# A two-part store of the s2 row, moved ahead in batch 0: a graph attention and graph convolution kernel

## The chip, the cores and the metric

The kernel runs on one core of a Trainium2 chip. The metric is the device time of one execution in microseconds (us). Engines are called by the names that the profile uses: PE is TensorE, DVE is VectorE, ACT is ScalarE, POOL is GpSimd, SP is SyncE, which only issues DMAs.

## The reference

There are 8 batches of x, each 1024 nodes by 256 features, and one 1024 x 1024 adjacency matrix of zeros and ones. Two layers follow each other; each adds its result to its input and normalises the rows.

```
h = x W                                   # 1024 x 256
s1, s2 = h a1, h a2                       # one number per node each
e[i,j] = leaky_relu(s1[i] + s2[j]) * adj[i,j]
att = softmax(e, over j)
x = layernorm(x + elu(att h + beta h))
norm_adj = adj scaled by 1/sqrt(degree) on both sides
out = layernorm(x + norm_adj (x weight) + bias)
```

The row s2[j] is what the change is about. Each score row i needs the whole of s2, on every one of the 128 partitions, while s2 is computed with one node per partition.

## The kernel before, in words

A batch is cut into 8 tiles of 128 nodes. Each engine runs a list of steps written out by hand: step n = 8 b + t works on tile t of batch b, with parts of the tiles ahead and behind. fp32 matrices are split into two rounded parts (hi and lo), and each product is made of three matmuls.

For a tile, ACT makes z = s2 + s1[i] (make_z, L575), DVE applies the leaky slope (leaky_of, L790), the mask and the row maximum (mask_and_max, L799), ACT the exponential (exp_of, L582), DVE adds the beta term and takes the reciprocal (scale_prob, L777). PE transposes the result (transpose_prob, L1005), ACT and DVE split it (round_pt L589, rest_of_pt L811), and PE multiplies it with h (attend, L968). make_z runs three tiles ahead of the tile that PE multiplies, so the first make_z of batch b + 1 comes in step t = 5 of batch b. The second layer runs alongside (accumulate, L1012, and times_w1), and the last part of a batch's output is finished during the next batch.

In steps t = 0 to 3 of batch b, PE also makes h of batch b + 1, two tiles a step (make_h). For each of these tiles DVE copies the two columns s1 and s2 from PSUM into `s12` (rest_of_h, L746, which raises `s_ready`). For batch 1 this is done before batch 0 runs, in steps n = -3 to -1.

The row s2 gets to all partitions by way of memory: SP stores the column `s12[:, b % 2, :, 1]` (128 partitions by 8 tiles, single fp32 numbers) into `s2_rows_d[b % 2]`, 4 KB in all, and then loads that row into `s2b` on all 128 partitions, 512 KB (broadcast_s2, L283 and L287). There is one buffer `s2b`, so the load waits for two things: that the store has landed (`s2_stored`), and that ACT has made z of the last tile of the batch before (`z_ready`). Batch 0 gets its row through PE instead, with no DMA.

All DMAs are issued by SP in one written order, and a wait holds everything behind it. In round_(b) the order is: load_xT(b + 1, 2), reload_x, load_xT(b + 1, 3), load_xT(b + 2, 0), load_xT(b + 2, 1), broadcast_s2(b + 1), then the stores of the output of batch b - 1 and reloads of x. load_xT waits until PE has made h of an earlier pair of tiles (`h_done`). In batch 0 SP loads the adjacency matrix and its transpose in blocks of 512 KB, each of which waits for its buffer: adjT block 7 waits until block 3 has been split, adj blocks 5 to 7 until the adjT block that stood in their place has been split. broadcast_s2(1) comes after all of these. adjT block 7 is rounded by DVE in step n = 1 (round_adjT, L724).

Of the kernel before, what the change touches and what calls it, by code (L numbers as in the profile page):

```python
# [39 lines left out]
T = N // P  # L40
# [13 lines left out]
def build(nc, x, xT, adj, adjT, W0, a, beta, W1, bias, out):  # L54
    s2_rows_d = nc.dram_tensor("s2_rows_d", (2, T, P), F32).ap()
    with ExitStack() as ctx:
        def sb(name, shape, dt=F32):
            return ctx.enter_context(nc.sbuf_tensor(name, shape, dt))
# [4 lines left out]
        def sem(name):  # L63
            return ctx.enter_context(nc.semaphore(name))
# [32 lines left out]
        s12 = sb("s12", [P, 2, T, 2])  # L97
# [60 lines left out]
        s_ready, s2row_done, s2b_ready = sem("s_ready"), sem("s2row_done"), sem("s2b_ready")  # L158
        s2_stored, s2b_in = sem("s2_stored"), sem("s2b_in")
# [27 lines left out]
        def batch_live(b):  # L187
            return 0 <= b < B
# [12 lines left out]
        def early_raw(b, q):  # L201

            if b == 1 and q < 2:
                return xT_sb[:, q, :, :]
            s = T + 2 * q if b == 0 else 2 * q
            return x1[:, s:s + 2, :]
# [9 lines left out]
        def adjT_raw(k):  # L216

            if k == T // 2:
                return x1[:, T:T + 4, :].rearrange("p s d -> p (s d)")
            return adj_sb[:, k + T // 2 if k < T // 2 else k, :]  # L220
# [5 lines left out]
        def slot(u, t, shift=0):  # L226

            return (T * u + t + shift) % XS
# [15 lines left out]
        def last_pair(b, q):  # L244

            return b * PAIRS + q == B * PAIRS - 1
# [4 lines left out]
        @block.sync  # L251
        def _(sp):
            def load_xT(b, q):
                m = b * PAIRS + q
                sp.wait_ge(h_done, 2 * (m - 1))
                sp.dma_start(xT_sb[:, q % 2, :, :], xT[m]).then_inc(xT_in[q % 2], 16)

            def load_early(b, q):
                sp.dma_start(early_raw(b, q), xT[b * PAIRS + q]).then_inc(early_in[b][q], 16)

            def load_x(b, u, q):
                s = slot(u, 2 * q)
                sp.dma_start(x1[:, s:s + 2, :], x[b * PAIRS + q]).then_inc(x_in[s // 2], 16)

            def load_adj(t):
                if t == 4:
                    sp.wait_ge(adjT_split[0], 1)
                elif t > 4:
                    sp.wait_ge(adjT_split[t], 1)
                sp.dma_start(adj_sb[:, t, :], adj[t]).then_inc(adj_in[t], 16)  # L270

            def load_adjT(k):
                if k == 4:
                    sp.wait_ge(early_split[0][0], 1)
                    sp.wait_ge(early_split[0][1], 1)
                elif k > 4:
                    sp.wait_ge(adjT_split[k - 4], 1)
                sp.dma_start(adjT_raw(k), adjT[k]).then_inc(adjT_in[k], 16)

            def broadcast_s2(b):  # L280

                sp.wait_ge(s_ready, (b + 1) * T)
                sp.dma_start(s2_rows_d[b % 2].rearrange("m p -> p m"), s12[:, b % 2, :, 1],  # L283
                             allow_slow_non_contiguous=True).then_inc(s2_stored, 16)
                sp.wait_ge(s2_stored, b * 16)
                sp.wait_ge(z_ready, b * T)
                sp.dma_start(s2b[:, :], s2_rows_d[b % 2:b % 2 + 1].rearrange("o m p -> o (m p)").to_broadcast([P, N])  # L287
                             ).then_inc(s2b_in, 16)

            def store_out(c, q):  # L290
                s = slot(c % 2, 2 * q)
                sp.wait_ge(result_ready, c * PAIRS + q + 3)
                if last_pair(c, q):
                    sp.wait_ge(last_result_ready, 1)
                sp.dma_start(out[c * PAIRS + q], x1[:, s:s + 2, :]).then_inc(out_done[s // 2], 16)

            def reload_x(b, q):
                if 2 <= b < B:
                    sp.wait_ge(out_done[slot(b % 2, 2 * q) // 2], b // 2 * 16)
                    load_x(b, b % 2, q)  # L300

            def round_(b):

                if batch_live(b + 1):
                    load_xT(b + 1, 2)
                reload_x(b, 3)
                if batch_live(b + 1):
                    load_xT(b + 1, 3)
                for q in range(2):
                    if batch_live(b + 2):  # L310
                        load_xT(b + 2, q)
                if batch_live(b + 1):
                    broadcast_s2(b + 1)
                store_out(b - 1, 0)
                store_out(b - 1, 1)
                reload_x(b + 1, 0)
                store_out(b - 1, 2)
                reload_x(b + 1, 1)
                reload_x(b + 1, 2)
                store_out(b - 1, 3)  # L320

            load_early(0, 0)
            sp.dma_start(a_row, a).then_inc(a_in, 16)
            sp.dma_start(w0_raw, W0).then_inc(w0_in, 16)
            load_early(0, 2)
            load_early(0, 1)
            load_early(1, 3)
            load_early(1, 0)
            load_early(1, 2)
            load_early(0, 3)  # L330
            sp.dma_start(beta_bc[:, :], beta.to_broadcast([P, 1])).then_inc(beta_in, 16)
            load_early(1, 1)
            load_adj(1)
            sp.dma_start(w1_raw, W1).then_inc(w1_in, 16)
            load_adjT(0)
            load_adjT(2)
            load_adjT(1)
            load_adj(3)
            load_adj(0)
            load_adjT(4)  # L340
            load_xT(2, 0)
            load_adjT(5)
            load_adj(2)
            sp.wait_ge(deg_done[0], 1)
            load_x(0, 0, 0)
            sp.wait_ge(early_split[1][3], 1)
            load_x(0, 0, 3)
            sp.wait_ge(early_split[1][2], 1)
            load_x(0, 0, 2)
            load_x(0, 0, 1)  # L350
            load_adjT(3)
            load_adjT(6)
            load_adj(4)
            load_adjT(7)
            load_xT(2, 1)
            load_adj(5)
            sp.dma_start(bias_bc[:, :], bias.to_broadcast([P, D])).then_inc(bias_in, 16)
            load_adj(6)
            load_adj(7)
            broadcast_s2(1)  # L360
            sp.wait_ge(adjT_checked, T)
            sp.wait_ge(deg_done[7], 1)
            for q in range(PAIRS):
                load_x(1, 1, q)
            for b in range(1, B + 1):
                round_(b)
            for s in range(XS // 2):
                sp.wait_ge(out_done[s], 16 * (B // 2))
# [788 lines left out]
```

## Time and profile before

| | |
|---|---|
| median of 3 runs | 532.68 us (530.24 to 533.6) |
| profiled execution | 530.92 us, its span 529.1 us |
| busy: PE, DVE, ACT, POOL | 476.5, 465.0, 413.5, 387.8 us (90%, 88%, 78%, 73%) |
| waits of ACT for the broadcast of s2 | 11.9 us in 6 waits, the longest 3.8 |
| idle time of PE ahead of its transposes | 22.0 us |

The span runs from the first to the last instruction that the profile shows; the execution's own time lies 1.8 us above it. An idle engine costs time only where the next thing on the path waits for it, so the busy shares alone don't tell which of the four nearly full engines sets the end.

### The profile page before, as it was taken

Reading aid. Unit: us, or ns where it says so; the run is one execution under the profiler, and the core shown is the slowest. Engines: PE = TensorE matmul, PEld = TensorE weight load, DVE = VectorE, ACT = ScalarE, POOL = GpSimd, SP = SyncE. Lnnn points to the kernel's source line nnn. Section 1 sums busy time; section 2 is a strip of 40 time slices with the busy share of each in tenths; the row PEclk is TensorE's granted clock in tenths of the full one; section 3 lists DMA queues with packets and bytes.
Section 4 is the critical chain, followed back from the end, with each engine's and each line's share of the span. In section 5 each row is a group of like instructions: output and inputs, shape, how many; then the busy total and the mean of one; then the engine's idle time right before and its main releaser. Section 6 shows DMA issues by size and latency. Waiting matters only on the chain.

```text
span 529.1 us, 10366 instructions
## 1 busy us (share of the span) xinstructions
PE 476.5 (90%) x3358; PEld 435.7 (82%) x3358; DVE 465.0 (88%) x1290; ACT 413.5 (78%) x771; POOL 387.8 (73%) x526
## 2 busy tenths in 40 slices
PE   5756897999899999999999998999999998999963
PEld 4755786999898998989898898979898898889943
DVE  5999976999898989999899998999899988999636
ACT  4868866898689868897789967888789967997642
POOL 4455763986599767996699766997699767877653
PEclk9969998999999999999999999999999999999988
DMA  8671212011132111311122111321232011300112
GB/s 282 273 280 50 81 42 79 21 42 21 61 99 82 42 34 68 109 53 22 61 100 81 41 46 57 99 61 22 61 100 81 2 28 73 101 2 1 40 41 80
DMA packets 25049, 38.61 MB, mean 73 GB/s; under 512 B 9377, under 2 KB 9505, under 8 KB 24994
## 3 DMA queue, kind: packets, MB, share of 16 engines
q1 hardware_dynamic: 24994, 37.92, 22.4%
q8 instruction: 29, 0.48, 0.5%
q14 instruction: 26, 0.21, 0.2%
HBM read 29.49 MB, written 8.42 MB: 72 GB/s over the span
## 4 chain that ended last, share of the span: by engine, by line
DVE 30%; PE 22%; DMA 18%; POOL 11%; ACT 9%; issue 8%; SPq 1%; POOLq 0%; ACTq 0%; DVEq 0%
PE bank_att L968 10%; DMA s_rows_d<-s 8%; DMA s2b<-s_rows_d 6%; PE bank_acc L1012 5%; DVE score L799 5%; DVE pt_lo L811 4%; DVE score L790 4%; PE bank_mix L968 3%; PE bank_pt L1005 3%; DMA xT_sb<-xT_d 3%; ACT score L575 3%; POOL elu L417 2%; POOL xs_lo L387 2%; DVE gt_lo L754 2%; POOL x1s_lo L421 2%
## 5 line engine op out<-in xcount | busy, mean ns | idle before, releaser
L968 PE MATMUL bank_att<-h_hi,pt_hi 128*128 128x256 f32 x512 | 147.0, 287 | 11.6 <-DVE pt_lo L811 8.5
L968 PE MATMUL bank_att<-h_lo,pt_hi 128*128 128x256 f32 x512 | 144.9, 283 | 0.0
L968 PE MATMUL bank_att<-h_hi,pt_lo 128*128 128x256 f32 x512 | 144.9, 283 | 0.0
L968 PEld LDWEIGHTS bank_att<-h_hi,pt_hi 128*128 128x128 f32 x512 | 97.2, 190 | 23.4 <-DVE elu L820 10.4
L968 PEld LDWEIGHTS bank_att<-h_lo,pt_hi 128*128 128x128 f32 x512 | 97.3, 190 | 1.5
L968 PEld LDWEIGHTS bank_att<-h_hi,pt_lo 128*128 128x128 f32 x512 | 97.3, 190 | 0.0
L790 DVE SCALAR_TENSOR_TENSOR score<-score 128x1024 f32<-128x1024 f32 x64 | 82.3, 1287 | 13.5 <-ACT score L575 13.3
L421 POOL TENSOR_TENSOR x1s_lo<-elu,x1s_hi 128x256 fp32r<-128x256 f32 x64 | 66.1, 1032 | 35.1 <-ACT x1s_hi L600 29.7
L1005 PE MATMUL bank_pt<-ident,score 128*128 128x128 f32 x512 | 68.9, 277 | 22.0 <-DVE score L777 20.9
L811 DVE TENSOR_TENSOR pt_lo<-bank_pt,pt_hi 128x512 fp32r<-128x512 f32 x128 | 82.1, 680 | 3.6 <-ACT pt_hi L589 2.0
L575 ACT ACTIVATE score<-s2b,s 128x1024 f32<-128x1024 f32 x64 | 73.6, 1149 | 12.0 <-DMA s2b<-s_rows_d 11.9
L1012 PE MATMUL bank_acc<-adjT_hi,x1s_hi 128*128 128x512 f32 x256 | 78.0, 420 | 3.9 <-POOL x1s_lo L421 3.9
L614 ACT ACTIVATE elu<-bank_att,per_row 128x256 f32<-128x256 f32 x64 | 30.3, 474 | 64.4 <-PE bank_att L968 40.1
L1005 PEld LDWEIGHTS bank_pt<-ident,score 128*128 128x128 f32 x512 | 57.2, 141 | 26.3 <-DVE score L777 24.1
L589 ACT ACTIVATE pt_hi<-bank_pt 128x512 fp32r<-128x512 f32 x128 | 72.0, 594 | 8.7 <-PE bank_pt L1005 4.9
L799 DVE CUSTOM_DVE_ANT_0 score<-score,adj_sb 128x1024 f32<-128x1024 f32 x64 | 77.7, 1213 | 0.1
L582 ACT ACTIVATE score<-score,per_row 128x1024 f32<-128x1024 f32 x64 | 73.3, 1145 | 0.0
L1012 PE MATMUL bank_acc<-adjT_hi,x1s_lo 128*128 128x512 f32 x256 | 72.7, 401 | 0.0
L453 POOL TENSOR_TENSOR x<-x,elu 128x256 f32<-128x256 f32 x64 | 47.4, 740 | 32.0 <-DVE elu L820 32.0
L417 POOL TENSOR_TENSOR elu<-x,dis 128x256 f32<-128x256 f32 x64 | 65.1, 1017 | 7.1 <-ACT x L630 4.6
L1012 PEld LDWEIGHTS bank_acc<-adjT_hi,x1s_lo 128*128 128x128 f32 x256 | 48.9, 191 | 12.0
L1012 PEld LDWEIGHTS bank_acc<-adjT_hi,x1s_hi 128*128 128x128 f32 x256 | 43.8, 191 | 10.9 <-POOL x1s_lo L421 4.8
(156 smaller groups left out, 1115.9 us busy)
## 6 DMA issues: line engine op xcount, KB each, us to landing
x<-x_d SPq DMA_DIRECT2D x32, 256.0 KB, 2.8
out_d<-x SPq DMA_DIRECT2D x32, 256.0 KB, 2.0
xT_sb<-xT_d SPq DMA_DIRECT2D x26, 256.0 KB, 2.7
adj_sb<-adj_d SPq DMA_DIRECT2D x8, 512.0 KB, 4.8
adj_sb<-adjT_d SPq DMA_DIRECT2D x7, 512.0 KB, 5.3
s2b<-s_rows_d SPq DMA_DIRECT2D x7, 512.0 KB, 4.3
x<-xT_d SPq DMA_DIRECT2D x6, 256.0 KB, 4.0
x<-adjT_d SPq DMA_DIRECT2D x1, 512.0 KB, 11.0
```

Source lines behind the costliest of these rows:

```text
L417: pool.tensor_tensor(elu[:, :], x1[:, s, :], dis[:, k:k + 1].to_broadcast([P, D]), ALU.mult).then_inc(x1s_done, 1)
L421: pool.tensor_tensor(x1s_lo[:, t % 2, :], elu[:, :], x1s_hi[:, t % 2, :].bitcast(F32), ALU.subtract).then_inc(x1s_split, 1)
L453: pool.tensor_tensor(x1[:, s, :], x1[:, s, :], elu[:, :], ALU.subtract).then_inc(r_done, 1)
L575: nc.scalar.activation(score[:, m % ZR, :], s2b[:, :], ACT.Identity, bias=s12[:, m // T % 2, m % T, 0:1]).then_inc(z_ready, 1)
L582: nc.scalar.activation(z, z, ACT.Exp, bias=neg_max[:, k:k + 1], accum_out=row_sum[:, k:k + 1]).then_inc(exp_done, 1)
L589: nc.scalar.activation(pt_hi[:, 4 * i:4 * i + 4, :], bank_pt[i][:, :].rearrange("p (k q) -> p k q", k=4), ACT.Copy).then_inc(pt_rounded, 1)
L790: dve.scalar_tensor_tensor(out=z, in0=z, scalar=SLOPE, in1=z, op0=ALU.mult, op1=ALU.max).then_inc(leaky_done, 1)
L799: dve.tensor_tensor_reduce(out=z, in0=z, in1=adj_sb[:, m % T, :], scale=1.0, scalar=-3.4e38, op0=ALU.mult, op1=ALU.max, accum_out=row_max[ ...
L811: dve.tensor_tensor(pt_lo[:, 4 * i:4 * i + 4, :], bank_pt[i][:, :].rearrange("p (k q) -> p k q", k=4), pt_hi[:, 4 * i:4 * i + 4, :].bitcas ...
L968: mm = pe.matmul(bank, lhs[l](p), rhs[r](p), start=first and j == 0, stop=last and j == len(passes) - 1, skip_group_check=skip)
L1005: mm = pe.transpose(bank_pt[i][:, j * P:(j + 1) * P], score[:, (n + 1) % ZR, k * P:(k + 1) * P], ident[:, :])
L1012: mm = pe.matmul(bank_acc[2 * i + c][:, :], l[:, par, c * P:(c + 1) * P], r[:, k, i * HALF:(i + 1) * HALF], start=first and k == 0, stop=l ...
```

## The change

The store of s2 becomes a function of its own, which takes a range of tiles and waits only for the s2 of those tiles. In rounds 1 and later it is called twice, for tiles 0 to 5 between the two loads load_xT(b + 2, 0) and load_xT(b + 2, 1), and for tiles 6 and 7 where the whole store was. In batch 0 both calls stand after adj block 4 and ahead of adjT block 7, so ahead of xT pair 1 of batch 2, adj blocks 5 to 7 and the bias as well; the broadcast stays where it was. The semaphore of the stores counts 32 a batch instead of 16. What is computed, and all work of the other engines, is the same.

```diff
+            def store_s2(b, first, last):
+
+                sp.wait_ge(s_ready, b * T + last)
+                sp.dma_start(s2_rows_d[b % 2, first:last].rearrange("m p -> p m"), s12[:, b % 2, first:last, 1],
+                             allow_slow_non_contiguous=True).then_inc(s2_stored, 16)
+
             def broadcast_s2(b):
 
-                sp.wait_ge(s_ready, (b + 1) * T)
-                sp.dma_start(s2_rows_d[b % 2].rearrange("m p -> p m"), s12[:, b % 2, :, 1],
-                             allow_slow_non_contiguous=True).then_inc(s2_stored, 16)
-                sp.wait_ge(s2_stored, b * 16)
+                sp.wait_ge(s2_stored, b * 32)
                 sp.wait_ge(z_ready, b * T)
...
-                for q in range(2):
-                    if batch_live(b + 2):
-                        load_xT(b + 2, q)
+                if batch_live(b + 2):
+                    load_xT(b + 2, 0)
                 if batch_live(b + 1):
+                    store_s2(b + 1, 0, 6)
+                if batch_live(b + 2):
+                    load_xT(b + 2, 1)
+                if batch_live(b + 1):
+                    store_s2(b + 1, 6, T)
                     broadcast_s2(b + 1)
...
             load_adj(4)
+            store_s2(1, 0, 6)
+            store_s2(1, 6, T)
             load_adjT(7)
             load_xT(2, 1)
             load_adj(5)
```

## Rows read from the trace of the kernel before

**Rows 1.** Chain that ended last, whole span: shares by engine and line.

```profile
PE bank_att L968 10%; DMA s_rows_d<-s 8%; DMA s2b<-s_rows_d 6%; PE bank_acc L1012 5%; DVE score L799 5%; DVE pt_lo L811 4%; DVE score L790 4%; PE bank_mix L968 3%; PE bank_pt L1005 3%; DMA xT_sb<-xT_d 3%; ACT score L575 3%; POOL elu L417 2%; POOL xs_lo L387 2%; DVE gt_lo L754 2%; POOL x1s_lo L421 2%
```

**Rows 2.** Timeline of SP's DMA issues: start, duration of the issue (us), line, out<-in.

```profile
31.94 0.43 SPq L270 DMA_DIRECT2D adj_sb<-adj_d  x1
35.99 0.33 SPq L278 DMA_DIRECT2D adj_sb<-adjT_d  x1
...
62.80 0.43 SPq L283 DMA_DIRECT2D s_rows_d<-s  x1
73.67 0.34 SPq L287 DMA_DIRECT2D s2b<-s_rows_d  x1
...
123.78 0.38 SPq L283 DMA_DIRECT2D s_rows_d<-s  x1
136.03 0.33 SPq L287 DMA_DIRECT2D s2b<-s_rows_d  x1
...
255.14 0.33 SPq L287 DMA_DIRECT2D s2b<-s_rows_d  x1
...
302.59 0.38 SPq L283 DMA_DIRECT2D s_rows_d<-s  x1
312.32 0.33 SPq L287 DMA_DIRECT2D s2b<-s_rows_d  x1
...
362.86 0.38 SPq L283 DMA_DIRECT2D s_rows_d<-s  x1
...
421.57 0.38 SPq L283 DMA_DIRECT2D s_rows_d<-s  x1
```

**Rows 3.** Busy by window; last three columns: granted clock, DMA share, GB/s.

```profile
305.00:312.00 7.00, 7.00 (x54) 6.63 (x53) 6.19 (x15) 5.12 (x9) 4.09 (x7) 1.00 0.01 2
```

**Rows 4.** Timeline of ACT: start, duration (us); in brackets idle before, and releaser.

```profile
67.80 1.15 ACT L575 ACTIVATE score<-s2b,s 128x1024 f32<-128x1024 f32 x1
...
79.11 1.15 ACT L575 ACTIVATE score<-s2b,s 128x1024 f32<-128x1024 f32 x1 [3.78 <-DMA s2b<-s_rows_d]
...
129.71 1.15 ACT L575 ACTIVATE score<-s2b,s 128x1024 f32<-128x1024 f32 x1
...
139.97 1.15 ACT L575 ACTIVATE score<-s2b,s 128x1024 f32<-128x1024 f32 x1 [2.16 <-DMA s2b<-s_rows_d]
...
255.40 0.47 ACT L614 ACTIVATE elu<-bank_att,per_row 128x256 f32<-128x256 f32 x1 [3.25 <-remote]
```

**Rows 5.** Waits of PE and of ACT, 120 to 450 us: total, times, longest.

```profile
PE bank_pt L1005 <- DVE score L777: 6.7, 6, 1.6
...
ACT score L575 <- DMA s2b<-s_rows_d: 8.1, 5, 2.2
```

**Rows 6.** Timeline of PE: the first transposes of a tile (columns as in rows 4).

```profile
65.65 1.09 PE L1005 MATMUL bank_pt<-ident,score 128*128 128x128 f32 x8 [0.68 <-DVE score L777]
...
73.06 1.09 PE L1005 MATMUL bank_pt<-ident,score 128*128 128x128 f32 x8 [0.67 <-issue]
...
83.33 1.09 PE L1005 MATMUL bank_pt<-ident,score 128*128 128x128 f32 x8 [3.52 <-DVE score L777]
...
92.02 1.09 PE L1005 MATMUL bank_pt<-ident,score 128*128 128x128 f32 x8
...
322.26 1.09 PE L1005 MATMUL bank_pt<-ident,score 128*128 128x128 f32 x8 [1.62 <-DVE score L777]
...
381.41 1.09 PE L1005 MATMUL bank_pt<-ident,score 128*128 128x128 f32 x8 [0.54 <-DVE score L777]
```

**Rows 7.** Timeline of DVE (columns as in rows 4).

```profile
32.28 0.15 DVE L746 COPY s<-bank_acc 128x2 f32<-128x2 f32 x1
...
48.72 0.68 DVE L724 CAST adjT_hi<-adj_sb 128x1024 fp32r<-128x1024 f32 x1
...
116.62 0.15 DVE L746 COPY s<-bank_mix 128x2 f32<-128x2 f32 x1
```

**Rows 8.** Busy by window in batch 0 (columns as in rows 3).

```profile
85.00:87.00 2.00, 2.00 (x7) 1.54 (x6) 1.21 (x3) 1.63 (x3) 1.43 (x2) 0.50 0.38 144
```

## The prediction

> **What bounds the kernel now.** I read the chain of waits first. The store of the s2 row and its broadcast are on the path that sets the end [rows 1]: 8% and 6% of the span. No engine works in those two steps, so something must be standing still. SyncE's issue times say where [rows 2]. Seven times, once per batch from batch 0 to 6, the store of the next batch's row goes out and the broadcast follows when it has landed: 62.80 to 73.67, 123.78 to 136.03, 302.59 to 312.32. These three take 10.9, 12.2 and 9.7 us for 4 KB, most of it after the DMA engines are done: from 305 to 312 their share is 0.01 [rows 3].
>
> The reader of the broadcast is ScalarE's first make_z of the next batch. It stands still 3.78 us in batch 0 and 2.16 us in batch 1 [rows 4], 8.1 us in five stands from 120 to 450 [rows 5]. TensorE pays one link later: its transposes wait for the tile that comes out of that z, 3.52 us in batch 0 [rows 6], 6.7 us in six waits in batches 1 to 6 [rows 5]. Is that idle time paid in full? From the store of batch 4 to that of batch 5 is 60.27 us, and TensorE stood 1.62 us in it; from batch 5 to batch 6 is 58.71 us, with 0.54 us [rows 2, 6]. Idle differs by 1.08, the period by 1.56: yes, at least one for one.
>
> **The change, part by part.**
>
> *Batch 0: the store moves ahead of adjT block 7.* SyncE has issued adj block 4 at 32.37 (31.94 and 0.43 [rows 2]); the last s2 copy of batch 1 ends at 32.43 [rows 7]. Both new waits thus pass at once, the issues cost 2 x 0.38 us, and adjT block 7 waits for its own buffer until 35.99 anyway [rows 2]. Nothing more queues on SyncE. The broadcast then waits only for the last reader of the old row, make_z of tile 7, which ends at 68.95 [rows 4], and adj block 7 is issued before, at 62.8. So the broadcast goes at 69.0 instead of 73.67. It took 5.4 us to reach ScalarE (73.67 to 79.11), so it lands at 74.4; ScalarE is free at 75.33. The wait of 3.78 goes. TensorE's two tiles around it took 10.27 and 8.69 us (73.06 to 83.33 to 92.02), against 7.41 for the tile before (65.65 to 73.06) [rows 6]. The second is long because the idle took the granted clock down: 0.50 from 85 to 87 [rows 8], the lower of its two levels (1.2 for 2.4 GHz). Gain: 2.86 + 1.28 = **4.1 us**. From below: nothing, if the blocks put back cost as much (next); from above, the whole of ScalarE's 3.78 plus the clock's 1.28, 5.1.
>
> *What is put back: adjT block 7, xT pair 1 of batch 2, and what follows.* Only block 7 is needed soon: VectorE rounds it at 48.72, with no idle time ahead [rows 7]. The stores' packets stand behind adj block 4 and start at about 35.5 by an estimate (32.4 plus some 3 us for the blocks ahead in the rings, each as large as the broadcast, which lands in 3.9); a whole store issued then and taking 9.7 to 12.2 us lands at 45.2 to 47.7. If block 7 lands freely, its cover is ten microseconds; if it is held until the stores have landed, 1 to 3.5 us. Cost taken: 0; kept for the range: up to 2 us.
>
> That it is held has one witness. In batch 3 ScalarE stood 3.25 us for something that is no engine, and went on at 255.40, 0.26 us after the store's landing let the broadcast out at 255.14 [rows 2, 4]. The Trainium skill, DMA: Bandwidth & Descriptors, section "Queues, rings and completion order", has this as a rule: a DMA's semaphore increment lands only after every earlier write of that DMA engine, whatever the queue. The witness agrees. By the rule, block 7 counts as there only at 45 to 48, which leaves the sum as it is and makes the second rival below possible.
>
> *Batches 1 to 6: six tiles early, two late.* Part one waits for the s2 copy of tile 5, in batch 1 at 116.62 + 0.15 [rows 7], 7.0 us before the whole store's 123.78. Its issue falls between two xT loads that wait on TensorE's own progress, so nobody behind it on SyncE is held. Part two goes where the whole store went, at 123.78. When must it have landed? ScalarE is free at 137.81 (139.97 less 2.16); the broadcast takes 3.9 us here and 5.4 in batch 0; so by 132.4 to 133.9, that is 8.6 to 10.1 us after its issue. The other condition, the old row's last reader, is met at 130.86 [rows 4], ahead of that. The question of the case is therefore: does a quarter of the elements land a few microseconds sooner than all of them? No row has a store of another size in 4-byte pieces. The bounds are a quarter of the whole store from below (2.4 to 3.1 us) and the whole store from above (9.7 to 12.2). I take the lower half, say 3 to 6 us: the time lies behind 1,024 separate 4-byte writes, and a cost of 9 to 12 ns for each (9.7 to 12.2 us over 1,024) is what makes this store longer than anything of its bytes. Part one, with 768 of them, by that price lands 7.3 to 9.1 us after 116.8, so at 124 to 126, and holds part two little. Then the broadcast goes at 130.9, lands by 136.3, and the waits of ScalarE (8.1 us) go. TensorE gets back what it stood: **6.7 us**; bounds 0 and 8.1. It is enough that part two is faster by some 20% to get nearly all of it.
>
> *Sum:* 4.1 + 6.7 = 10.8 us. The profiled execution took 530.92 (span 529.1), so 520.1. It is 1.8 below the median of the runs, 532.68; from the median the sum is 521.9. I take 521.0. This case's own range: 518 to 524.5.
>
> **Rivals.**
>
> *Landing takes the same time whatever the size.* If most of the 10 us is one confirmation, or the writes of different rows of s2 proceed side by side, part two lands as late as the whole store did. Then batches 1 to 6 stay, and only batch 0 gains 4.1: 526.8 (528.6 from the median). For it: the engines move nothing for seven of the ten microseconds. Against: that time is two to three times what the broadcast takes for its 512 KB (3.9 and 5.4 us). The same page of the Trainium skill, section "Anatomy of one DMA", calls the fixed part of a DMA constant in size and mostly the target memory's receipt, some 2 us; its rule on small transfers is to join them. By that rule splitting gains nothing in batches 1 to 6. The 9.7 us [rows 2] are far above its figure, so the rest needs another source. Chance 0.24.
>
> *The two parts land one after the other, each at the full price.* Part one, out at 116.8, lands by 126.5 to 129; part two's writes, let go only then, need 9 to 10 more: 136 to 139 against 136.03 now. The middle of that, 1.5 us, in six batches is 9. In batch 0 both start at about 35.5 and end at 55 to 59; block 7 is held until then and VectorE stands 6 to 10 us at 48.72, against a gain of 4.1: net 4. Together 13 more: 544. It decides from the point where part two lands over 12.3 us after its issue. For it: ScalarE's stand in batch 3. Against: writes of one DMA already overlap, 1,024 in 10 us. Chance 0.10.
>
> *Partly.* Part two lands 9 to 10 us after its issue, or the freed waits turn into others: VectorE and GpSimd also run in the chain, and ScalarE's 3.25 us may recur elsewhere. Half of the 6.7 is had: 523.5 to 526. Chance 0.08.
>
> **How the numbers follow.** The forecast has 0.58. The range reaches from 517.5, a little more than the upper bounds of both terms allow for (5.1 + 8.1 from 530.9), over the size-independent landing, to 529.5: the slower rival (0.10) is left out and some 0.06 at the edges. A measurement of this kernel can tell about 1% from no change (5.3 us; its three runs differ by 3.4). Faster by over 1%: the forecast, half of "partly" and a sixth of the size-independent case, 0.66. Within 1%: the rest of those, 0.24. Slower: 0.10.
>
> **What would show it.** In the profile after: ScalarE's waits for the broadcast fall from 11.9 us (3.78 and 8.1) to under 1; the broadcast is issued some 7 us after part two and just behind make_z of the last tile; TensorE's long waits at the batch turns are gone and the clock stays up from 80 to 90; the round of block 7 on VectorE comes at 48 to 49 with no idle ahead. If part two to broadcast is still 9 to 12 us in batches 1 to 6, the price per element is wrong. If VectorE stands ahead of 49, the blocks put back were not covered. The forecast fails most simply if the landing hangs on the number of writes to one row, which the split leaves as it was.

## The result and the profile after

The changed kernel took 540.72 us (median of 4 runs, 539.38 to 545.15) against 532.96 us before: a ratio of 1.017, interval 1.010 to 1.024. It is 1.7% slower, where 521.0 us was forecast, and outside the predicted range. The profiled execution took 539.38 us with a span of 537.6 us, 8.5 us more than before.

The time was first won, then lost. SP's DMA issues in the changed kernel (start, duration of the issue, line, out<-in; L283 is the store, L290 the broadcast) answer to [rows 2]:

```profile
31.90 1.64 SPq L283 DMA_DIRECT2D s_rows_d<-s  x2
35.61 0.34 SPq L278 DMA_DIRECT2D adj_sb<-adjT_d  x1
...
68.98 0.33 SPq L290 DMA_DIRECT2D s2b<-s_rows_d  x1
...
111.46 0.38 SPq L283 DMA_DIRECT2D s_rows_d<-s  x1
115.47 0.33 SPq L256 DMA_DIRECT2D xT_sb<-xT_d  x1
118.44 0.38 SPq L283 DMA_DIRECT2D s_rows_d<-s  x1
131.48 0.33 SPq L290 DMA_DIRECT2D s2b<-s_rows_d  x1
...
425.51 7.36 SPq L283 DMA_DIRECT2D s_rows_d<-s  x2
441.35 0.33 SPq L290 DMA_DIRECT2D s2b<-s_rows_d  x1
```

In batch 0 the broadcast goes at 68.98 instead of 73.67, as forecast. At 118.44, where batch 1's whole store stood at 123.78, the kernel is 5.3 us ahead. But part two, a quarter of the elements, keeps the broadcast waiting 13.0 us, where the whole store took 12.2. In batches 1 to 5 this time is 12.3 to 14.1 us. Only in batch 6, where there is no xT load between the parts, is it 8.9 us (the second store of the pair is issued at 432.49, 0.38 before the pair ends).

The waits of PE and ACT from 118 to 460 us (total, times, longest), which answer to [rows 5]:

```profile
PE bank_pt L1014 <- DVE score L786: 17.0, 5, 4.1
PE bank_att L977 <- DVE pt_lo L820: 2.1, 6, 0.4
...
ACT score L584 <- DMA s2b<-s_rows_d: 19.9, 6, 4.7
```

The 6.7 us of PE's stands that were to go became 17.0. And the stands cost more than their length. PE's timeline around the ends of batches 1 and 5 (start, duration, in brackets the idle before), and busy time by window with the granted clock in the third column from the end:

```profile
86.69 1.09 PE L1014 MATMUL bank_pt<-ident,score 128*128 128x128 f32 x8
...
129.29 1.03 PE L1014 MATMUL bank_pt<-ident,score 128*128 128x128 f32 x8
...
131.10 1.10 PE L1021 MATMUL bank_acc<-adjT_hi,x1s_lo 128*128 128x512 f32 x4
...
140.02 1.97 PE L1014 MATMUL bank_pt<-ident,score 128*128 128x128 f32 x8 [3.57 <-DVE score L786]
...
143.33 1.10 PE L1021 MATMUL bank_acc<-adjT_hi,x1s_lo 128*128 128x512 f32 x4
...
391.34 1.11 PE L1014 MATMUL bank_pt<-ident,score 128*128 128x128 f32 x8 [2.49 <-DVE score L786]
...
393.95 1.90 PE L1021 MATMUL bank_acc<-adjT_hi,x1s_lo 128*128 128x512 f32 x4
```

```profile
140.00:142.00 2.00, 1.98 (x9) 1.98 (x10) 1.82 (x6) 1.26 (x3) 1.77 (x4) 0.50 0.04 8
142.00:144.00 2.00, 2.00 (x7) 1.55 (x7) 1.84 (x4) 1.97 (x4) 1.66 (x3) 0.72 0.00 0
...
393.00:395.00 2.00, 2.00 (x6) 1.54 (x6) 2.00 (x5) 2.00 (x5) 1.90 (x4) 0.50 0.02 7
```

The row at 86.69 answers to 92.02 of [rows 6]: batch 0's gain is 5.3 us, and the clock stays up there. After the stand of 3.57 us the clock is at its lower level (0.50 from 140 to 142). The same work, from the transposes to the end of the last of these matmuls, takes 2.9 us from 129.29 and 4.4 us from 140.02, so 1.5 us go to the clock. Four of the five stands are followed by the lower clock. After those of 3.97 and 4.12 us it costs about 2.3 us each. After that of 2.49 us the transposes still run at full speed (1.11 us) and the clock falls right behind them, to 0.50 from 393 to 395, which costs 1.5 us. Only after the stand of 2.85 us does it stay up.

The account for batches 1 to 6: stands 17.0 against 7.5 us in the same window before (one short wait more than in [rows 5]), so 9.5 more; the clock about 7.7 in the four places; PE's waits for the split of the transposed tile (pt_lo) fall from 4.9 to 2.1 us, which gives 2.8 back. Together that is 14.4. Measured: 8.5 us lost in all and 5.3 won in batch 0, so 13.8.

Where did part two's time go? The DMA engines in these windows (last three columns: granted clock, DMA share, GB/s):

```profile
116.00:117.00 1.00, 1.00 (x7) 0.86 (x6) 1.00 (x4) 1.00 (x3) 0.00 (x0) 1.00 0.33 66
117.00:119.00 2.00, 2.00 (x15) 1.74 (x14) 2.00 (x8) 2.00 (x4) 1.82 (x3) 1.00 0.00 0
119.00:125.00 6.00, 6.00 (x46) 5.65 (x45) 4.81 (x13) 4.00 (x9) 4.09 (x6) 1.00 0.17 36
125.00:131.00 6.00, 6.00 (x49) 5.83 (x48) 5.96 (x20) 4.40 (x9) 3.87 (x8) 1.00 0.03 1
```

The xT block of 256 KB, issued at 115.47 behind part one, moves a quarter of its bytes from 116 to 117, then nothing for two microseconds, then the rest in a trickle of 36 GB/s until 125. Part two stands behind it and shares that trickle. After 125 next to nothing moves, and the landing still takes 6.5 us. The block put back in batch 0 shows the same holding. The issues of adjT block 7, before (33 to 50 us) and after (35.5 to 50 us), with the time to landing last:

```profile
adj_sb<-adjT_d SPq DMA_DIRECT2D x1, 512.0 KB, 3.1
```

```profile
adj_sb<-adjT_d SPq DMA_DIRECT2D x1, 512.0 KB, 12.5
```

The bytes themselves came late: 31 GB/s from 38 to 46 us, which is about 250 KB, and 261 GB/s from 46 to 48, some 520 KB, for this block and the xT block of 256 KB behind it. Block 7 landed at 48.1, and DVE takes it at 48.67 with no idle ahead:

```profile
48.67 0.68 DVE L733 CAST adjT_hi<-adj_sb 128x1024 fp32r<-128x1024 f32 x1
```

### The profile page after: what moved, and what is told of

The parts are those of the page before. It is cut to its first block, busy times and chain, and to the rows that moved or that the text cites. A ratio compares the mean times of both kernels' runs of the same rounds, so it can differ in the third digit from the quotient of the medians.

```text
span 537.6 us, 10373 instructions
## 1 busy us (share of the span) xinstructions
PE 480.4 (89%) x3358; PEld 441.4 (82%) x3358; DVE 466.1 (87%) x1290; ACT 413.8 (77%) x771; POOL 389.7 (72%) x526
## 4 chain that ended last, share of the span: by engine, by line
PE 30%; DVE 26%; DMA 18%; ACT 10%; POOL 8%; issue 6%; SPq 0%; POOLq 0%; ACTq 0%; DVEq 0%
DMA s_rows_d<-s 12%; PE bank_att L977 11%; PE bank_acc L1021 8%; PE bank_pt L1014 5%; DVE pt_lo L820 5%; DMA s2b<-s_rows_d 4%; PE bank_mix L977 4%; DVE score L799 3%; DVE score L808 3%; DVE gt_lo L763 3%; ACT score L584 2%; ACT pt_hi L598 2%; PE bank_acc L977 2%; POOL elu L426 1%; POOL x1s_lo L430 1%
## 5 line engine op out<-in xcount | busy, mean ns | idle before, releaser
L430 POOL TENSOR_TENSOR x1s_lo<-elu,x1s_hi 128x256 fp32r<-128x256 f32 x64 | 67.8, 1059 | 43.4 <-ACT x1s_hi L609 38.2
L1014 PE MATMUL bank_pt<-ident,score 128*128 128x128 f32 x512 | 71.6, 284 | 29.0 <-DVE score L786 28.3
L584 ACT ACTIVATE score<-s2b,s 128x1024 f32<-128x1024 f32 x64 | 73.6, 1149 | 19.9 <-DMA s2b<-s_rows_d 19.9
L1014 PEld LDWEIGHTS bank_pt<-ident,score 128*128 128x128 f32 x512 | 59.6, 145 | 33.0 <-DVE score L786 31.3
L1021 PE MATMUL bank_acc<-adjT_hi,x1s_hi 128*128 128x512 f32 x256 | 80.2, 430 | 3.9 <-POOL x1s_lo L430 3.9
L426 POOL TENSOR_TENSOR elu<-x,dis 128x256 f32<-128x256 f32 x64 | 61.8, 966 | 6.1 <-ACT x L639 3.0
L1021 PEld LDWEIGHTS bank_acc<-adjT_hi,x1s_hi 128*128 128x128 f32 x256 | 45.3, 198 | 11.0 <-POOL x1s_lo L430 4.8
```

What stands on the lines that cost most here:

```text
L426: pool.tensor_tensor(elu[:, :], x1[:, s, :], dis[:, k:k + 1].to_broadcast([P, D]), ALU.mult).then_inc(x1s_done, 1)
L430: pool.tensor_tensor(x1s_lo[:, t % 2, :], elu[:, :], x1s_hi[:, t % 2, :].bitcast(F32), ALU.subtract).then_inc(x1s_split, 1)
L584: nc.scalar.activation(score[:, m % ZR, :], s2b[:, :], ACT.Identity, bias=s12[:, m // T % 2, m % T, 0:1]).then_inc(z_ready, 1)
L1014: mm = pe.transpose(bank_pt[i][:, j * P:(j + 1) * P], score[:, (n + 1) % ZR, k * P:(k + 1) * P], ident[:, :])
L1021: mm = pe.matmul(bank_acc[2 * i + c][:, :], l[:, par, c * P:(c + 1) * P], r[:, k, i * HALF:(i + 1) * HALF], start=first and k == 0, stop=l ...
```

## Experiments

The runs were made on three chips, none known to be that of the first comparison. Each is compared with the kernel before on its own chip, which took 519.4 to 523.7 us there. Runs given without a ratio are single executions.

**Batch 0 alone.** The rounds have the whole store again, behind both xT loads:

```
 in round_(b):  load_xT(b + 2, 0); load_xT(b + 2, 1); store_s2(b + 1, 0, T); broadcast_s2(b + 1)
```

> Only batch 0 has the change: its store goes out in two parts ahead of adjT block 7; in rounds 1 and later the store is whole again and stands behind both xT loads. Both theories: the trace of the changed kernel shows batch 0 some 5.3 us shorter (the transposes that came at 92.02 come at 86.69) and the later batches longer. If the two parts of the change are independent of each other, this kernel is 5.3 us faster than the kernel before, about 527.7 (ratio 0.990), and adjT block 7 still lands just before VectorE needs it.

Measured: 516.22 against 520.26 us, ratio 0.992 (0.989 to 0.994). The gain, 4.0 us, is of the expected kind and a little smaller.

**The rounds alone.** Batch 0 as before, the split in the rounds:

> Only rounds 1 and later have the change (six tiles early, two late, an xT load between them); batch 0 has the whole store where it was before. If the parts are independent: 5.3 us slower than the changed kernel, about 546 (ratio 1.025), with ScalarE waiting 3 to 4.7 us for the broadcast in batches 1 to 5 as in the changed kernel.

Measured: 522.17 us, ratio 1.005 (1.002 to 1.008). Slower, as expected in sign, but by 1.9 us and not by 13. ACT waits 6.5 us in all for the broadcast, of which 2.6 in batch 0, where the store is whole, and 1.8 at most in the rounds. Part two to broadcast is 9.8 to 11.4 us in batches 1 to 5, in batch 1 so:

```profile
120.47 0.38 SPq L283 DMA_DIRECT2D s_rows_d<-s  x1
130.30 0.33 SPq L290 DMA_DIRECT2D s2b<-s_rows_d  x1
```

**The xT load behind the broadcast.** The changed kernel, and:

```diff
-                if batch_live(b + 2):
-                    load_xT(b + 2, 1)
                 if batch_live(b + 1):
                     store_s2(b + 1, 6, T)
                     broadcast_s2(b + 1)
+                if batch_live(b + 2):
+                    load_xT(b + 2, 1)
```

> The changed kernel with one difference: the load of xT pair 1 no longer stands between the two parts of the store but behind the broadcast. Theory 'held': the packets of anything that follows a store of 4-byte pieces in the same rings are held back until those pieces have landed, so the xT block was slow and part two came behind it; part two by itself still needs the 8.9 us that batch 6 of the changed kernel shows, where no xT load stands between. Then part two to broadcast is 8 to 9.5 us in all batches, ScalarE's waits for the broadcast fall to under 1 us each, and the time is 520 to 524. Theory 'per element' (the price is that of each 4-byte piece, and only the xT block was in the way): part two to broadcast is about 7 us, set by make_z of the last tile, and the time is 519 to 521. If the xT block is not the cause, part two to broadcast stays at 12 to 14 us and the time at 540.

Measured: 515.96 us, ratio 0.990 (0.987 to 0.993). SP's issues of batch 1 (the second store at 114.09 + 6.98 = 121.07):

```profile
114.09 7.36 SPq L283 DMA_DIRECT2D s_rows_d<-s  x2
128.70 0.33 SPq L290 DMA_DIRECT2D s2b<-s_rows_d  x1
```

Part two to broadcast is 7.6 us here and 7.6 to 7.8 in five batches of six (9.2 in batch 3), against 9.8 to 11.4 with the xT block between, on the same chip. It is the landing that sets it, as make_z of the last tile had ended 0.5 us or more before each broadcast. That lies between what 'per element' and 'held' allowed. ACT's waits for the broadcast are gone. So the xT block is what makes the split slower than the whole store. Most of part two's time remains, however, which speaks against 'per element'. Against batch 0 alone on this chip, 516.22 us, the split in the rounds gains nothing clear of noise.

**Two tiles alone.** Only tiles 6 and 7 are stored from round 1 on, and a 512-byte store (`mark_d`) behind the wait shows the landing. All kernels with this mark also wait at the start for the constant that it stores:

> The kernel before, but from round 1 on only tiles 6 and 7 of s2 are stored (256 pieces of 4 bytes, no part one; tiles 0 to 5 keep the values of batch 1, so that much of the computation is left out). Behind the wait for the landing stands a 512-byte store, whose issue shows when the part landed, whatever make_z does. Theory 'per element': it is issued 3 to 4.5 us after the part. Theory 'held' with a landing that hardly depends on the size: 7 to 9 us. In the kernel before the whole store took 9.6 to 12.2 us.

```profile
122.56 0.38 SPq L290 DMA_DIRECT2D s_rows_d<-s  x1
130.21 0.24 SPq L293 DMA_DIRECT2D mark_d<-ident  x1
```

7.6 to 8.0 us in the six batches. A store of a quarter of the elements, with no part one ahead of it, takes nearly as long as the whole one, which on this chip (batch 0 alone, its later batches) takes 8.3 to 10.6. The price per element, on which the forecast rested, is refuted. In batch 0 this kernel stores the whole s2 twice, into different rows, one store right behind the other: both had landed 11.5 us after the first was issued, so 2,048 pieces take little longer than 1,024.

**The change again.**

> The changed kernel itself, once more, beside the kernel before on the same chip. The two parts run singly gave -4.3 us (batch 0) and +2.5 us (rounds) on a chip where the kernel before took 520.26 us. If they add up, this comes out 1 to 3 us faster than before on such a chip, and only on a chip where the store lands as slowly as in the first two traces (9.6 to 12.2 us whole, 12.3 to 14.1 us from part two to broadcast) is it 7 to 8 us slower.

Measured on a second chip: 520.49 against 519.4 us, ratio 1.002 (0.999 to 1.004). Part two to broadcast is 9.7 to 10.8 us with the xT block between, and ACT waits 4.3 us in all, 1.2 at most. The gain of 1 to 3 us that was expected did not come: here the loss of the rounds takes back what batch 0 wins.

**32-byte pieces.** Each partition's eight values side by side in memory, make_z with a stride of eight:

```diff
-                sp.dma_start(s2_rows_d[b % 2].rearrange("m p -> p m"), s12[:, b % 2, :, 1], ...)
+                sp.dma_start(s2_rows_d[b % 2], s12_cols[:, b % 2, 1, :])
```

> The kernel before with another layout of s2 and no split: each partition's eight s2 values lie side by side, so the store is 128 pieces of 32 bytes instead of 1,024 of 4 bytes, the row in memory is ordered by partition and then tile, and make_z reads the broadcast row with a stride of eight. Theory 'pieces' (the landing hangs on the 4-byte pieces, in all or on one line of memory): the store lands in 2 to 4 us, the broadcast is set by make_z of the last tile (7.1 to 7.3 us after the store), ScalarE's waits for it go in all seven batches, and the time falls by 5 to 11 us if make_z still takes 1.15 us. Theory 'confirmation' (a store to memory with 128 rows takes 7 to 8 us to be confirmed whatever its pieces): the broadcast comes 8 to 10 us after the store as before and the time stays. If the stride makes make_z slower by 0.5 us or more, 64 times, some of the gain is lost, visible in the duration of make_z.

Measured: 552.43 us, ratio 1.064. ACT no longer waits for the broadcast at all, but make_z takes 2.34 us instead of 1.15. On the landing it decides nothing: make_z of the last tile, itself slower, sets the broadcast.

**One tile, side by side and padded.** The same 128 pieces of 4 bytes; in the second kernel each has a row of 512 bytes to itself (`pad_d`):

> As the run with two tiles alone, but only tile 7 of s2 is stored from round 1 on: 128 pieces of 4 bytes side by side in memory (seven tiles keep the values of batch 1). Two tiles alone landed 7.6 to 8.0 us after their issue. Theory 'line' (pieces that go to the same line of memory wait for each other, different rows run side by side): again 7 to 8 us, since each line gets as many pieces. Theory 'count' with a large fixed part: 7 us or a little less. Theory 'per element': under 3 us.

> As the run before it, 128 pieces of 4 bytes, but each goes to a row of its own, 512 bytes from the next, in a scratch tensor (no tile's s2 is renewed for the broadcast after batch 1). Theory 'line': no piece waits for another, the landing comes within 2 to 3.5 us. Theories 'count' and 'confirmation': as with the pieces side by side, 7 to 8 us.

One batch of each, side by side and then padded:

```profile
125.18 0.33 SPq L290 DMA_DIRECT2D s_rows_d<-s  x1
132.66 0.24 SPq L293 DMA_DIRECT2D mark_d<-ident  x1
```

```profile
124.57 0.33 SPq L291 DMA_DIRECT2D pad_d<-s  x1
125.98 0.24 SPq L293 DMA_DIRECT2D mark_d<-ident  x1
```

6.6 to 7.5 us against 1.4 to 1.7, the first at or below what 'line' allowed, the second below. Same count, same size, same source, and one differs from the other only in how close the pieces lie in memory, and in the tensor that takes them. Neither a confirmation of fixed length nor a price per piece survives this. That pieces which are neighbours in memory wait for each other is the reading that is left; the runs show the effect of the distance, not the waiting itself.

**The whole store, and wider pieces.**

> The kernel before, with a 512-byte store behind the wait for the landing, whose issue shows when the whole store (1,024 pieces of 4 bytes, eight rows) landed. One tile alone landed in 6.6 to 7.5 us, two in 7.6 to 8.0. Theory 'line' (pieces for the same line of memory wait for each other, different lines run side by side): a little more than two tiles, 8 to 10.5 us. Theory 'count': with one tile at 7 and two at 7.8 a line through both gives 13 us for eight. 'Per element' from the padded tile's 1.4 us: 11 us.

> The store whole and at its old places, but the s2 of two tiles lies side by side in each piece: 512 pieces of 8 bytes, half as many for each line of memory; make_z reads the broadcast row with a stride of two. The 512-byte store behind the wait is in it as well. Theory 'line': lands in 4 to 6 us, so the broadcast waits for make_z of the last tile alone (7.1 us after the store), in batch 0 too, and if make_z stays at 1.15 us the time falls as in the run with only batch 0 changed or a little more: ratio 0.985 to 0.993. If the stride of two costs make_z as much as the stride of eight did (2.34 us), it is slower by 6%. Theory 'confirmation': landing stays at 7 to 8 us.

> The same with four tiles side by side: 256 pieces of 16 bytes, a quarter as many for each line. Theory 'line': lands in 2.5 to 4 us. make_z with a stride of four takes between 1.15 us (no cost) and 2.34 us (as with eight).

One batch of each, whole in 4-byte, 8-byte and 16-byte pieces:

```profile
123.28 0.38 SPq L285 DMA_DIRECT2D s_rows_d<-s  x1
134.32 0.24 SPq L288 DMA_DIRECT2D mark_d<-ident  x1
```

```profile
119.61 0.38 SPq L288 DMA_DIRECT2D s_rows_d<-s  x1
122.90 0.24 SPq L292 DMA_DIRECT2D mark_d<-ident  x1
```

```profile
130.11 0.38 SPq L288 DMA_DIRECT2D s_rows_d<-s  x1
131.68 0.24 SPq L292 DMA_DIRECT2D mark_d<-ident  x1
```

The whole store lands in 8.8 to 11.3 us over the seven batches, the top of it above what 'line' allowed. The mark costs nothing that shows: this kernel took 523.68 us, the kernel before 523.71. With 8-byte pieces the store lands in 3.2 to 4.8 us, with 16-byte pieces in 1.6 (3.2 in batch 0), both mostly below what was expected. The bytes are the same 4 KB. make_z pays for the stride. The groups of make_z with a stride of two, and of four (busy, mean ns, then idle before):

```profile
L585 ACT ACTIVATE score<-s2b,s 128x1024 f32<-128x1024 f32 x64 | 78.9, 1233 | 0.0
```

```profile
L585 ACT ACTIVATE score<-s2b,s 128x1024 f32<-128x1024 f32 x64 | 138.7, 2167 | 0.0
```

The stride of two is nearly free against 1.15 us: ratio 0.989 (0.985 to 0.992), with no split and nothing moved. The stride of four is not: 549.9 us.

**On two chips again.**

> The changed kernel with the xT load behind the broadcast, once more beside the others. On the earlier chip its ratio was 0.990, part two landed 7.6 to 7.8 us after its issue (as two tiles alone do) in five batches of six. Expected again: 0.987 to 0.993, and part two to broadcast 7 to 8.5 us. On a chip where the whole store takes 10 us and more, the gain should be larger, since it takes all of ScalarE's waits away.

> The changed kernel on one more chip. In the first comparison it was 1.7% slower (part two to broadcast 12.3 to 14.1 us), in the second 0.2% (9.7 to 10.8 us). Theory: the cost of the rounds follows the time from part two to the broadcast, since ScalarE is free about 14 us after part two and the broadcast itself needs 4 to 5 us; so with 9.7 to 10.8 us the ratio is 0.995 to 1.003, with 12 us and more it is 1.01 to 1.02.

> Batch 0 alone changed, beside it on the same chip: ratio 0.989 to 0.993 as before, whatever the store takes, since the stores of batch 0 have landed long before the broadcast may go.

> The changed kernel with the xT load behind the broadcast, beside both. If the xT load between the parts is the whole of what separates the changed kernel from this one, part two to broadcast is 7 to 9 us here on any chip and the ratio 0.985 to 0.991; on a chip where the whole store takes 10 us and more the distance to the run with batch 0 alone is 3 us or more, on others under 1.5 us.

The xT load behind the broadcast: 515.47 us beside 523.71 on the third chip, ratio 0.986 (0.982 to 0.989), with part two to broadcast 7.8 to 8.4 us and 9.6 in batch 3. On the second chip once more, side by side: the change 1.002 (0.999 to 1.005), batch 0 alone 0.995 (0.992 to 0.998), xT behind 0.992 (0.989 to 0.994), the last two less of a gain than expected. The change comes last, and the time from part two to the broadcast goes with it: 9.9 to 11.0 us with xT between, 7.5 to 7.9 us in five batches of six without (9.6 in batch 3). Why batch 3 is slower in all three runs of this kernel was not shown. The distance between the last two, 0.9 us, lies within the noise of the two. The whole store took 10 us and more in three of six batches here (8.3 to 11.2 in all), for which 3 us or more was expected, but it made ACT wait only 0.8 us, so there was little to take away. On the third chip it makes ACT wait 3.5 us in batches 1 to 6 (whole, with the mark), and there the kernel with xT behind gains 8.2 us instead of 4.0.

## Why the prediction was wrong

- *Batch 0, 4.1 us.* Right in its mechanism, mis-sized: 5.3 us in the trace, a little above the upper bound. The tile of 7.41 us that the sum took as the normal one had a stand of 0.67 us in it; the two tiles now take 6.59 and 7.09 us (from transposes at 73.01 to 79.60 to 86.69). On the other chips the gain was 3.1 to 4.0 us. PE's stand there was shorter, 2.37 us in the run with the rounds alone, and the matmuls behind it ran at full speed, 7.14 us to the next tile instead of 8.69, so there was no clock to win back:

```profile
81.56 1.09 PE L1013 MATMUL bank_pt<-ident,score 128*128 128x128 f32 x8 [2.37 <-DVE score L785]
...
84.35 1.10 PE L1020 MATMUL bank_acc<-adjT_hi,x1s_lo 128*128 128x512 f32 x4
...
88.70 1.09 PE L1013 MATMUL bank_pt<-ident,score 128*128 128x128 f32 x8
```

- *Cost of the blocks put back, 0.* Right, with little to spare: block 7 was held, landed at 48.1 as the case in which it waits for the stores has it (45 to 48), and came 0.6 us ahead of need. When those stores landed no row shows. The rule of semaphore increments that the prediction cites would hold back only the sign that the block is there; here its bytes came late as well. The row behind it, 3.1 against 12.5 us, is stronger than the one stand of ACT that the prediction had as its witness; that stand did not come back in the changed kernel's trace, nor in the runs with the whole store in the rounds (batch 0 alone, whole with the mark).
- *Part two lands in 3 to 6 us.* This is the step that failed, and the term of 6.7 us hung on it. It was the lower half between a quarter of the whole store and all of it, chosen because 4-byte writes seemed to be paid one by one. By itself such a store takes 7.6 to 8.0 us; one tile takes 6.6 to 7.5. The split divides the s2 row by tiles, and tiles are rows in memory, so each part has just as many pieces lying next to each other as the whole. The prediction names this last, as the simplest way to fail, and gave it too little weight.
- *Part one holds part two little, and nobody behind it is held.* True of part one by itself: with nothing between them part two takes 7.6 to 7.8 us (9.2 in batch 3), as two tiles alone do. What failed as well is the xT block between the parts, whose price was put at nothing because nobody waits for it on SP; that part two has to get past its bytes was not costed. Taking it away brings part two from 9.8 to 11.4 us down to these values.
- *ScalarE's waits go, 6.7 us back.* They grew, from 8.1 to 19.9 us. That a stand of TensorE is paid in full, read there from one pair of batches, the account above bears out, with the clock on top. The deadline worked out in that step, 8.6 to 10.1 us after part two, was right: with 7.5 to 9.6 us the waits are gone, with 9.7 to 10.8 they are 4.3 us, with 12.3 to 14.1 they are 19.7 (8.9 us in batch 6 adds 0.2).
- *Rivals.* The size-independent landing (0.24) was right about the landing, but its time, 526.8, left out the xT block. The figure of some 2 us that it quotes from the Trainium skill, DMA: Bandwidth & Descriptors, section "Anatomy of one DMA", is one for DMAs issued by GpSimd, and SP issues these. The padded tile's 1.4 to 1.7 us are near it, the neighbours' 6.6 us and more are not. The rival of two landings one after the other (0.10, decided at 12.3 us) came nearest, 544, and part two to broadcast was on its side of that point in four turns of six and just at it in a fifth. Its own mechanism held only half: without xT between, the parts don't delay each other, and its loss in batch 0 did not come. That its 544 lies 3 us from the result is luck. In *Partly*, the upper figure should be 525.2 and not 526 (532.68 less 4.1 and half of 6.7).

What stays open is the size of the loss in the first comparison. There part two took 12.3 to 14.1 us and the whole store 9.6 to 12.2; later part two took 9.7 to 11.4, on two chips, and the whole store 8.3 to 11.3, on three. That the waits follow from that time, and the clock from the waits, the rows above show: in the second comparison PE stood 0.7 us at most behind these waits, and the clock stayed at its upper level through all the rounds. Why part two landed some 2.5 us later in the first was not shown, since no later run came as slow.

## What to carry to other kernels

A store that scatters single values next to each other in memory is not cheaper for being cut in rows; look at which pieces are neighbours, and widen the pieces if a reader can bear a stride of two. A load that SP issues right behind such a store is held back by it (12.5 us instead of 3.1), and a second store behind that load comes late too, so put no load between such stores when something waits for their landing. One line of order was worth 1% here, 1.002 against 0.992; most of what this kernel gains over the kernel before (0.986 to 0.992) is batch 0's (0.992 and 0.995 alone). Storing the row in 8-byte pieces gains about as much (0.989, against 0.986 on the same chip) with no split at all. When a wait moves by a few microseconds, price the clock as well as the stand, in both directions.

## What the runs showed of the hardware

- 128 pieces of 4 bytes land in memory 6.6 to 7.5 us after their issue when they lie side by side and in 1.4 to 1.7 us when they lie 512 bytes apart. The Trainium skill, DMA: Bandwidth & Descriptors, section "Specifications", says that a transfer under 512 bytes is done by reading, changing and writing back. Pieces that wait for each other's turn on the same bytes fit it, though no run shows that step itself; the runs add that 4-byte pieces are slow only where they have neighbours.
- The same 4 KB land in 8.8 to 11.3, 3.2 to 4.8 and 1.6 us (3.2 in batch 0) as pieces of 4, 8 and 16 bytes.
- A 512 KB load issued 2 to 4 us behind two such stores landed after 12.5 us instead of 3.1; for eight of those the DMA engines moved 31 GB/s.
- An fp32 activation over 1,024 columns takes 1.15 us when its input is read with a stride of one, 1.23 with two, 2.17 with four and 2.34 with eight.
